# Zero products ahead of the maximum products of two sequences, and a new order of the work

## What was changed

Ahead of the products of each maximum pair of sequences 0 and 1, TensorE runs two rounds of two products of zeros (64 rows, 512 columns, bf16), one in each half of the array, into the two banks of the pair. The real products then overwrite them. `length`, the planner's table of durations, counts the zeros. All values of `AT` and `LATER` are replaced, and with them the order of the instructions on all engines and the banks. The expert work, the transfers and the arithmetic of the result are the same.

```diff
-AT = dict(weight_ahead=71.384, tables=-64.9334, fill=-29.3806, fill_step=12.5334, routed0=7.285, routed1=-2.7858,
+AT = dict(weight_ahead=142.2642, tables=-59.9359, fill=-105.5787, fill_step=20.4702, routed0=-4.1395, routed1=1.5804,
...
-LATER = {("act", "T"): (-157.39, -77.55, -242.86, -407.06, -207.52, -222.08, -47.77, -39.89, 63.25, -135.12, -68.02,
-         -384.91),
+LATER = {("act", "T"): (22.24, 44.97, -201.06, -298.12, -295.59, -358.25, -212.84, -293.25, -64.0, -78.17, 57.85,
+         -115.78),
...
 READ = dict(ln1_stats=650, router=450, count=300, rank=900)
+
+WARMED, WARMING = 2, 2
...
+        if kind == "max_pair" and key[0] < WARMED:
+            taken, lasts = taken + 215 * WARMING, lasts + 215 * WARMING
...
                 for pair in range(2):
                     take("max", s, 2 * w + pair)
+                for _ in range(WARMING if s < WARMED else 0):
+                    for pair in range(2):
+                        zero = idle[KS * pair:KS * pair + KS, :]
+                        pe.matmul(bank("max", s, 2 * w + pair), zero[:, 0:P], zero, start=True, stop=True)
+                for pair in range(2):
                     for k, i, at in MAX_UNITS[b]:
                         last = score(bank("max", s, 2 * w + pair), half, pair, 2 * (block % 2) + k, 0, i * P, 1, 0, i * P + P, at)
                     last.then_inc(full("max", s, 2 * w + pair), 1)
```

More of the change, by code:

```diff
@@ L46 @@
-PHASES = 12
-LATER = {("act", "T"): (-157.39, -77.55, -242.86, -407.06, -207.52, -222.08, -47.77, -39.89, 63.25, -135.12, -68.02,
-         -384.91),
[L49 to L109, removed]
[34 rows of a table removed]
-         ("pool", "gather"): (-33.88, -157.77, -227.11, -217.43, -202.59, -215.11, -102.14, -30.3, -171.07, -318.16,
-         -166.09, -212.45),
-         ("pool", "ln1"): (174.59, 26.16, -3.88, -124.34, -93.73, -62.72, 41.82, 65.38, 110.82, 123.7, -99.89, 88.85),
-         ("pool", "ln2"): (96.48, -104.51, -130.46, -88.47, -181.52, 127.14, 209.21, 188.39, 410.85, -0.93, -30.71,
-         -44.16),
-         ("pool", "low"): (265.29, 142.7, 393.68, 365.86, 144.66, 68.78, 163.7, 193.59, 401.09, 547.92, 353.79,
-         298.9),
-         ("pool", "rest"): (471.68, 433.66, 723.24, 633.72, 412.92, 458.27, 564.11, 577.11, 594.71, 594.07, 588.69,
-         638.72),
-         ("pool", "rope"): (-151.6, -49.37, -245.0, -8.51, 244.63, 176.82, -17.11, -137.37, -70.15, 226.07, -101.7,
-         -17.25),
-         ("pool", "scatter"): (-46.82, 99.31, 36.28, 118.16, 61.78, -46.98, 80.69, 264.16, 121.73, 117.7, 88.69,
-         40.84),
-         ("pool", "scores"): (-0.74, -96.81, -205.51, -110.39, -171.56, -203.59, 141.91, 76.77, 67.21, 56.62, -11.24,
-         4.66),
-         ("pool", "shared_rows"): (-125.36, -263.99, -242.97, -161.9, -488.49, -254.25, -163.15, -135.97, -77.73,
-         225.59, 169.35, -12.71),
-         ("sp", "fill"): (128.14, 9.67, 109.17, 50.67, 239.55, 214.96, 206.58, 6.5, -116.13, -41.68, -121.4, 214.29),
-         ("sp", "load_residual"): (151.04, 142.13, 62.11, 6.02, 90.61, 198.92, 416.75, 466.31, 226.24, 129.86, -56.85,
-         -168.9),
-         ("sp", "load_rows"): (-76.59, -118.86, 82.33, -17.74, -245.8, -259.77, -332.25, -65.45, 78.82, -116.87,
-         -269.15, -175.08),
-         ("sp", "load_x"): (-374.25, -222.66, -473.69, -360.64, -250.57, -267.39, -267.66, -292.4, -325.23, -323.99,
-         -338.78, -228.98),
-         ("sp", "maxima"): (15.1, -211.01, -248.14, -98.94, -168.97, -8.13, -56.21, -128.5, -225.52, -136.38, -195.65,
-         -139.84),
-         ("sp", "out_rows"): (-208.46, -135.36, -309.7, -111.13, -230.94, -125.96, -112.11, -12.14, -37.43, 24.51,
-         -3.57, 236.32),
-         ("sp", "stack"): (221.96, 55.46, 114.86, 454.27, 425.89, 209.69, 46.61, 223.13, 203.51, 525.09, 470.39,
-         273.03),
-         ("sp", "store_parts"): (-101.61, -131.66, -90.88, -75.29, -30.85, 73.26, -151.68, -44.65, -3.25, -33.24,
-         319.46, 220.94),
-         ("sp", "store_rows"): (101.98, -6.01, 101.41, 139.7, 247.75, 202.72, 110.75, 147.06, 56.66, 142.88, -21.88,
-         33.4),
-         ("sp", "tables"): (-594.81, -453.33, -314.6, -383.5, -215.88, -326.68, -107.5, -223.81, -352.82, -359.89,
-         -353.98, -391.18),
-         ("sp", "weight"): (-82.3, 157.95, 93.15, 156.47, 9.89, 36.12, 68.36, 234.45, 36.15, 196.93, 69.13, 23.08)}
@@ new lines @@
+AT = dict(weight_ahead=142.2642, tables=-59.9359, fill=-105.5787, fill_step=20.4702, routed0=-4.1395, routed1=1.5804,
+          routed2=21.0809, stay=0.2206, values=-13.6196, v=17.0708, rows1=8.2144, maxima1=-71.7505, heads_T0=36.5189,
+          heads_T1=-161.1069, out_T=31.4903, out=-109.855, ln1_stats=-68.6932, ln1=-8.8549, x1_T=23.4176,
+          router=3.9558, weights=64.7165, load_residual=62.121, load_x=11.7351, x_T=-31.8653, project0=-51.5596,
+          project1=-63.5278, rope=31.0932, rest=79.1767, low=-37.6282, store_parts=-151.7335, stack0=-71.3388,
+          stack1=-51.6613, rows0=-27.3714, maxima0=-85.2256, count=-48.9231, rank=-77.2035, scatter=115.384,
+          scatter_step=1.8601, shared=24.1513, shared_step=2.3505, routed=49.615, margin=0.5017, apart=2.5806,
+          T=0.5978, tanh=64.2738, glu=-31.302, down=-31.084, stored=-6.0429, weight_late=-12.5098, gather=-18.3107,
+          gather_step=0.0, combine=24.1816, lull_from=-117.0719, lull_to=22.8452, lull=2.0901,
+          routed_last_but_one=-4.6897, routed_last=-20.574, apart_last=0.2954, gather_last=32.2001,
+          gather_step_last=0.132, combine_last=15.9704, dense=6.3536, dense_step=0.4485, dense_tanh=14.8041,
+          dense_glu=58.6208, dense_down=89.0723, dense_mix=-20.7844, dense_weight=-71.8691, dense_weight_step=12.3994)
@@ new lines @@
+PHASES = 12
+LATER = {("act", "T"): (22.24, 44.97, -201.06, -298.12, -295.59, -358.25, -212.84, -293.25, -64.0, -78.17, 57.85,
+         -115.78),
+         ("act", "dense_tanh"): (395.43, 368.46, 410.54, 346.35, 86.01, 289.42, 168.58, 25.96, 59.74, 297.54, 257.46,
+         13.11),
+         ("act", "down"): (542.75, 835.75, 784.33, 513.43, 635.77, 856.92, 738.72, 542.75, 570.61, 606.96, 175.06,
+         70.37),
+         ("act", "out"): (-269.63, -198.96, -212.56, -316.85, -456.8, -448.47, -449.46, -720.92, -468.25, -460.56,
+         -660.93, -631.11),
+         ("act", "rest"): (361.17, 348.86, 429.6, 512.21, 588.61, 878.24, 806.86, 432.25, 400.5, 678.41, 866.47,
+         804.61),
+         ("act", "rope"): (656.78, 506.51, 490.16, 479.79, 654.44, 760.32, 674.41, 391.11, 148.44, 10.67, 278.9,
+         447.94),
+         ("act", "scores"): (16.32, 71.62, -163.21, -134.83, 95.83, 304.43, -161.54, -154.48, 102.35, 56.16, -120.49,
+         -11.98),
+         ("act", "stack_first"): (-221.19, -341.48, -386.77, -232.96, -7.5, -79.1, -85.14, 34.29, 63.57, 26.27,
+         -218.9, 72.61),
+         ("act", "store_last"): (-134.67, -313.52, -421.93, -476.38, -553.82, -568.1, -333.75, -178.21, -320.68,
+         -489.32, -417.45, -540.22),
+         ("act", "tanh"): (398.17, 458.94, 264.52, 367.48, 473.59, 427.18, 424.28, 92.22, 295.96, 123.5, 396.59,
+         59.29),
+         ("act", "v"): (49.66, -27.58, -142.14, -126.79, -86.8, -579.7, -477.54, -94.2, -320.34, 264.29, 105.12,
+         103.27),
+         ("act", "values"): (44.46, 310.95, 321.98, 595.41, 283.26, 9.07, -440.39, -634.63, -388.82, -188.09, 152.45,
+         21.48),
+         ("act", "weights"): (405.04, 481.65, 394.44, 396.87, 302.15, 387.12, 449.25, 365.19, 535.18, 495.07, 475.03,
+         451.38),
+         ("act", "x1_T"): (123.56, -134.47, -80.04, 47.2, -43.97, -137.62, -124.47, 5.08, -35.74, 171.62, 385.33,
+         333.35),
+         ("act", "x_T"): (-261.36, -284.2, -550.97, -611.4, -432.21, -370.55, -424.52, -26.32, -409.01, -640.63,
+         -332.79, -276.08),
+         ("dve", "combine"): (-594.66, -687.7, -629.43, -729.16, -645.21, -704.7, -905.0, -1091.71, -1088.53,
+         -1067.96, -1006.92, -882.22),
+         ("dve", "count"): (-34.67, -306.78, -400.95, -208.58, -115.76, -189.1, -363.44, -86.88, -118.68, -147.83,
+         -499.23, -686.94),
+         ("dve", "dense_glu"): (458.51, 328.09, 460.66, 532.19, 488.11, 368.0, 304.37, 109.88, 302.74, 556.25, 426.28,
+         481.22),
+         ("dve", "glu"): (-302.74, -241.02, 3.84, -266.95, -456.36, -204.27, -317.82, -273.13, -140.43, -127.52,
+         -96.92, 9.58),
+         ("dve", "heads_T"): (-315.96, 37.51, -314.38, -337.16, -133.88, -203.43, -276.1, -440.05, -151.03, -194.7,
+         11.58, 71.53),
+         ("dve", "ln1"): (-208.28, -313.56, -291.36, -365.22, -251.03, -234.56, -26.42, 26.76, 11.42, 58.25, 264.57,
+         105.51),
+         ("dve", "ln1_stats"): (243.67, 105.32, 121.06, 231.76, 53.57, 223.45, 281.56, 6.89, -179.06, 96.41, -55.61,
+         44.12),
+         ("dve", "ln2"): (-1151.57, -797.68, -1121.91, -1152.98, -953.06, -752.42, -848.98, -949.76, -1000.47,
+         -888.96, -1050.99, -670.09),
```

(99 more changed lines are left out.)

## The computation

```python
scores = jnp.einsum('bhqd,bhkd->bhqk', q, k) / dk ** 0.5
scores = jnp.where(causal, scores, -jnp.inf)
attn = jax.nn.softmax(scores, axis=-1)
out = jnp.einsum('bhqk,bhkd->bhqd', attn, v)
...
x = _layernorm(x + attention(x))
shared_out = jnp.einsum('tsh,shd->td', jax.nn.silu(sg) * su, sw2)
cw = (jax.nn.one_hot(sel, E) * rw[..., None]).sum(axis=1)
moe_out = jnp.einsum('te,teh,ehd->td', cw, jax.nn.silu(g) * u, w2)
x = _layernorm(x + moe_out + shared_out)
```

## Where the time went without the edit

| | before |
|---|---|
| time, median of 3 runs | 619.36 us |
| profiled execution: its own time | 617.07 us |
| its span | 615.2 us |
| TensorE (PE) busy | 536.2 us, 87% |
| VectorE (DVE) busy | 489.8 us, 80% |
| ScalarE (ACT) busy | 314.4 us, 51% |
| GpSimd (POOL) busy | 308.8 us, 50% |
| mean granted TensorE clock | 0.93 |

### Profiler output for the unedited kernel

The page is one execution under the profiler, slowest core; times in us unless marked ns, Lnnn a source line. Parts: engine busy times, 40 slices in busy tenths (PEclk is TensorE's granted clock), DMA queues, the critical chain, the costliest instruction groups (busy, mean ns, idle before and its releaser), DMA issues.

```text
span 615.2 us, 14706 instructions
## 1 busy us (share of the span) xinstructions
PE 536.2 (87%) x4350; PEld 356.7 (58%) x4350; DVE 489.8 (80%) x1981; ACT 314.4 (51%) x744; POOL 308.8 (50%) x517
## 2 busy tenths in 40 slices
PE   6478797988999989999999999999967996999842
PEld 3222244635656556656667667567757995886521
DVE  3498899887999999899899979878813872768873
ACT  3105665465766666667766657674732452531200
POOL 5403645456353566657873656364781523144431
PEclk9776799879999999999999999999996998999885
DMA  5882231355445346454674366444463699861111
GB/s 167 231 234 75 76 101 37 113 155 183 114 105 167 102 151 177 115 164 116 188 192 133 115 203 187 138 123 116 124 176 108 167 271 308 263 204 29 45 35 35
DMA packets 74670, 88.31 MB, mean 144 GB/s; under 512 B 9824, under 2 KB 56928, under 8 KB 74592
## 3 DMA queue, kind: packets, MB, share of 16 engines
q1 hardware_dynamic: 67408, 77.74, 43.1%
q0 software_dynamic: 3584, 7.35, 3.8%
q10 hardware_dynamic: 3600, 2.30, 1.4%
HBM read 66.11 MB, written 20.84 MB: 141 GB/s over the span
## 4 chain that ended last, share of the span: by engine, by line
PE 58%; DVE 15%; issue 9%; another core or an unknown queue 6%; ACT 4%; DMA 4%; SPq 2%; POOL 1%; ACTq 0%; DVEq 0%
PE ps L1407 12%; PE ps L1269 10%; PE ps L1313 9%; PE ps L1419 7%; DVE sums L1526 4%; PE ps L1429 4%; PE ps L1255 2%; PE ps L1324 2%; ACT probs L1117 2%; PE ps L1436 2%; PE ps L1391 1%; DVE gate L1658 1%; DMA rows_out<-y_routed 1%; PE ps L1340 1%
## 5 line engine op out<-in xcount | busy, mean ns | idle before, releaser
L1526 DVE CUSTOM_DVE_ANT_0 sums<-ps,mask_sb 128x384 bf16<-128x384 f32 (+3 forms) x512 | 218.1, 483 | 22.1 <-PE ps L1269 18.2
L1117 ACT ACTIVATE probs<-ps 128x512 f32<-128x512 f32 x320 | 170.8, 609 | 51.6 <-PE ps L1269 47.5
L1051 POOL TENSOR_SCALAR_AFFINE_SELECT probs<-probs 128x256 f32<-128x256 f32 (+1 forms) x320 | 114.0, 368 | 124.4 <-ACT probs L1117 118.2
L1269 PE MATMUL ps<-stack 64*128 64x256 bf16 (+3 forms) x1024 | 118.8, 315 | 19.6 <-DMA stack<-parts_scratch 7.9
L1407 PE MATMUL ps<-xgT,w_tile 128*128 128x128 f32 x672 | 93.1, 286 | 1.7 <-issue 0.7
L1407 PEld LDWEIGHTS ps<-xgT,w_tile 128*128 128x128 f32 x672 | 84.2, 199 | 8.5 <-issue 7.1
L1658 DVE SCALAR_TENSOR_TENSOR gate<-th,ps 128x256 f32<-128x256 f32 x116 | 48.4, 417 | 49.7 <-ACT th L1181 45.2
L1269 PEld LDWEIGHTS ps<-stack 64*128 64x128 bf16 x1024 | 42.6, 96 | 76.0 <-issue 17.9
L1073 POOL DMA_INDIRECT yg<-rows_out,slot x56 | 53.8, 961 | 63.2 <-DVE acc L1706 34.3
L1313 PE MATMUL ps<-probs,va 128*32 128x512 f32 (+3 forms) x1024 | 81.2, 460 | 3.1 <-POOL probs L1051 1.8
L1181 ACT ACTIVATE th<-ps 128x256 f32<-128x256 f32 x116 | 45.1, 391 | 57.2 <-PE ps L1407 42.8
(11 more groups left out here) (119 smaller groups left out, 706.2 us busy)
## 6 DMA issues: line engine op xcount, KB each, us to landing
w_tile<-in_experts SPq DMA_DIRECT2D x92, 384.0 KB
stack<-parts_scratch SPq DMA_DIRECT2D x106, 128.0 KB
parts_scratch<-parts SPq DMA_DIRECT2D x16, 384.0 KB
xg<-rows_in SPq DMA_DIRECT2D x18, 256.0 KB
rows_out<-y_routed SPq DMA_DIRECT2D x61, 64.0 KB
rows_in<-zeros SPq DMA_DIRECT2D x14, 192.0 KB, 2.9
x_t<-in_x SPq DMA_DIRECT2D x8, 256.0 KB
x_r<-in_x SPq DMA_DIRECT2D x8, 256.0 KB
```

Source lines behind the costliest of these rows:

```text
L1051: pool.affine_select(out=area, in_=area, compare_op=ALU.is_ge, fill=0.0, base=0, pattern=pattern, channel_multiplier=-1).then_inc(masked, 1)
L1117: act.activation(probs[:, (s * NB + v) % PRING, :], bank("scores", s, v), ACT.Exp, scale=SCALE)\
L1269: return pe.matmul(into[:, at:at + width], here[:, stationary, at_s:at_s + P], here[:, moving, at_m:at_m + width], start=True, stop=True)
L1526: ins = dve.tensor_tensor_reduce(sums[:, use % 2, at:at + w], bank("max", s, u)[:, at:at + w], mask_sb[:, S - w:S], -1.0, 3.0e38, ALU.add, ...
```

## On the chip

Run time went up by 2.9%.

| | before | after |
|---|---|---|
| time, median of 10 runs each | 618.65 us | 630.65 us |
| profiled execution: its own time | 617.07 us | 627.39 us |
| its span | 615.2 us | 625.6 us |
| TensorE busy | 536.2 us | 540.1 us |
| VectorE busy | 489.8 us | 492.8 us |

The ratio to the kernel before is 1.0287, 95% interval [1.0222, 1.0353]: slower, at a higher clock. Ratios here leave out disturbed runs, and in this pair of kernels that makes a difference: the plain quotient of the two medians is 1.0194. So the loss is 2 to 3%; which end of that is right, these runs don't settle.

A forecast was written before the change was run, and what follows sets the result against it. Between about 28 and 56 us no single engine owned the span, with VectorE full and TensorE at a low clock; from 50 us the chain was mostly TensorE. 619.4 + 6 (zeros) - 8 (clock) - 3 (new constants) = 614 us, range 601 to 629.

The forecast's parts named there:

- 3 us in favour of the new constants: Over the whole span: replacing every constant that orders all five engines, priced by no row, gains 3 us, widely uncertain.
- The gain is the clock: Zeros keep TensorE at 2.4 GHz: value blocks 1.7 + 2.1 us, score products perhaps 2, dip at 108 us perhaps 2; 8 us.
- the 2 us for the clock at 108 us: Part of the clock's 8 us: the clock dip at 108 us, avoided by the zeros, gives perhaps 2 us.
- The price of the zeros: TensorE: sequence 0's zeros beside a saturated VectorE cost about 1 us; sequence 1's, where TensorE is mostly busy, 5 us.
- Zeros and clock together: Two terms of the sum: plus 6 us for the zero products on TensorE, minus 8 us for its higher clock.
- The way to the other side: Sequence 1's zeros wholly on TensorE's path, low clock returns, new order loses a few us: 627 us; slower by over 1%: 0.28.

## Looking back

### Why the prediction was wrong

The forecast was 614 us, 0.9% faster, with a range of 601 to 629. The change made the kernel slower: 630.65 us against 618.65 by medians (1.0194), by the estimated ratio 1.0287 (interval 1.0222 to 1.0353), and in a later set of runs 626.58 us against 615.28, 1.0183 [1.0132, 1.0233]. The main cause is the new order of the instructions that came with the zeros, not the zeros: with all new constants and no zero product the kernel took 628.46 us beside the same 615.28, 1.0221 [1.0174, 1.0268]. This split was made only in the later runs.

- **The term that failed: 3 us in favour of the new constants.** The diff replaces every constant that orders the five engines, and the prediction took 3 us off for that. It measured about 13 us against (628.46 less 615.28). The prediction named the term as one that no row prices, and then gave it a sign all the same.
- **Where the order loses.** TensorE's total busy time less what is done says what it has still to do. At 240 us that was 332.4 us after against 331.0 before, at 360 us 226.0 against 214.2. The stretch between had only waits of TensorE of at most 0.5 us before, and has waits of 3.2, 3.8 (two together), 2.0, 1.1 and 1.1 us after. The 3.8 us are waits for VectorE, which is held up by GpSimd: the new order puts a layer norm and a combination of VectorE beside two of GpSimd's 128x1024 operations. Four layer-norm instructions took 3.36 us instead of 1.11, and eight of the combination 4.28 instead of 2.3. With GpSimd made to wait for these groups (and for a router choice), the layer norm took 1.11 us again, the combination 3.40, and TensorE's waits fell from 3.8 to 0.7 us. The kernel went from 626.58 to 623.42 us, with intervals that overlap (1.0132 to 1.0233, and 1.0082 to 1.0189), so the mechanism is shown and its worth is not.
- By the Trainium skill, "SBUF — State Buffer", section "SBUF: two separate sides", a VectorE instruction in a 2-port mode, or with two inputs in SBUF beside a GpSimd instruction that reads SBUF, shares a pair of ports with GpSimd as an exclusive lock, held for a whole instruction. The trace agrees, since each held-up group gained about the length of one GpSimd operation (2.13 to 2.35 us).
- **A stop near 290 us, whose worth is open.** ScalarE, VectorE and TensorE stand beside four gathers that GpSimd starts 1.25 us apart, and TensorE waits 3.1 us. With four of its gathers moved later this wait fell to 0.3 us, but the last one came too late for the combination, and the kernel took 629.78 us against 625.63 without the move. The kernel before has stops of this kind at other places, one of 5.1 us at 460 us, and over the whole span its waits for ScalarE's copy of values are longer (7.2 us against 4.1). What is left of the 13 us wasn't taken apart. TensorE's waits for VectorE's hidden values grew from 6.8 to 16.7 us over the whole span, and only 3.8 of these are the ones above.
- **"The gain is the clock": 8 us.** The clock rose as forecast between 28 and 56 us, from 0.50 to 0.85, 1.00 and 0.86 in three stretches of 4 us, and the first block of value products shrank from 4.01 to 2.36 us. The worth was wrong. In the old order, with the zeros alone added and the clock up from 0.64 to 0.83 (28 to 60 us), that block also took 2.36 us, but started 1.7 us later, and the kernel took 618.16 us beside 614.42, 1.007 [1.0032, 1.0108]. The second sequence ended at the same time (141.86 us before, 142.08 with the zeros). VectorE was busy for 30.27 of those 32 us before and 29.97 with the zeros. The prediction saw VectorE full and still added TensorE's saved time nearly whole. Nor is the fast block the zeros' merit in the new order, where it took 2.36 us without them as well. And the 2 us for the clock at 108 us failed in the mechanism: in the old order the zeros left it at 0.50.
- By the Trainium skill, "TensorE: Matmul & The Clock Gate", section "What's actually happening", the gate follows how busy the array has lately been. The trace agrees: in the new order TensorE was busy for 22.22 of the 32 us from 28 to 60 us without zeros and 26.64 with them, and the clock was 0.73 and 0.87.
- **The price of the zeros, 1 us for sequence 0 and 5 for sequence 1.** Sequence 0's zeros alone gave 1.0041 [0.9999, 1.0083] and both sequences' 1.007 in the old order, each with the clock's gain already in it. In the new order they cost nothing measurable (626.58 us with, 628.46 without). Zeros and clock together were forecast at 2 us of gain; they come out near zero in the new order and at about 4 us of loss in the old.
- **The way to the other side** that the prediction gave, 627 us, comes near the measured time, but for the most part by luck: it puts the zeros of sequence 1 on TensorE's path and takes "a few us" for the new order, and the order was the main part.

### What to carry to other kernels

When a diff carries a rebuilt order of all engines beside a small visible edit, the order is the larger unknown. Split the two on the chip before explaining either: the old order with the edit, and the new order without it. A higher clock is worth time only where TensorE owns the stretch; look at the engine beside it, and if that one is full, the saved time is idle time. When a stretch of the new trace shows waits, add up the same kind of wait over the whole of both traces before counting it as a loss, as an order can move it from one place to another. Look also at which GpSimd instruction stands beside which VectorE instruction: here such a pair made a group of VectorE 2 us longer. A repair that delays work has to be checked against its next reader.

### What the runs showed of the hardware

- Zero products with 64 rows, in pairs on both halves of the array, raised the granted clock from 28 to 60 us: in the new order to 0.93 and 0.87 in two profiles, against 0.71 and 0.73 in two without them. They don't hold it throughout. In the first of these profiles it stayed at 1.00 from 32 to 48 us, with TensorE busy for only 2.00 of the last 4 us, and fell to 0.71 behind that; in the second it was at 0.64 from 44 to 48 us already.
- Four indirect gathers started 1.25 us apart, each 0.94 us long, went with a gap of 3.6 us between the end of the value products and ScalarE's copy of them, while ScalarE, VectorE and TensorE all stood. In all six traces of the new order with the gathers in place, the copy starts 1.1 us after the last gather ends. With the gathers moved, TensorE's wait fell from 3.1 to 0.3 us. Why it happens no run shows.
- Two VectorE comparisons of 128x32 took 2.48 us beside a GpSimd operation of 2.13 us, and 0.29 us apart from it. Beside GpSimd's shorter mask operations, eight instructions of VectorE took 3.40 us, and 2.32 us without them.
